# Masked cross attention: exponentials of four units added pairwise on VectorE, one denominator product for each pair

### What does this kernel compute?

```python
logits = jnp.einsum('bhqd,bhkd->bhqk', q, k) / jnp.sqrt(jnp.asarray(dh, q.dtype))
neg = (1.0 - mask.astype(q.dtype)) * -1000000000.0
logits = logits + neg[:, None, :, :]
attn = jax.nn.softmax(logits, axis=-1)
attn = attn * group_prob[:, None, :, :]
out = jnp.einsum('bhqk,bhkd->bhqd', attn, v)
```

### What was edited?

In each batch the units 6, 7, 24 and 25 become summed units. After weighing such a unit, VectorE adds to its exponentials, in place in `e_ring`, those of the unit two before it (the same head half of the chunk before). Units 4, 5, 22 and 23 then have no denominator product; that of the summed unit, which now waits for VectorE's addition in place of ScalarE's exponential, stands for both. ScalarE's exponential that takes over the slot of the unit two before waits for that addition too.

```diff
+        SUMMED = (6, 7, 24, 25)
...
                             pe.wait_ge(v_out, G0 + b * GPB + c // CPG + 1)
-                            if masked:
-
-                                pe.wait_ge(exp_out, n + 1)
+                            if masked and t + 2 not in SUMMED:
+
+                                if t in SUMMED:
+                                    pe.wait_ge(weighted_out, n + 1)
+                                else:
+                                    pe.wait_ge(exp_out, n + 1)
                                 for j in range(4):
                                     nc.tensor.matmul(
...
                                 act.wait_ge(mixed_out, n - 3)
+                            if masked and (u - 2) % NU in SUMMED:
+
+                                act.wait_ge(weighted_out, u - 1)
                             nc.scalar.activation(e_ring[:, k, :, :].rearrange("p (r c) t -> p r (c t)", r=2),
...
                                 dve.wait_ge(mixed_out, u - 3)
-                            nc.vector.tensor_tensor(g_ring[:, k, :, :], e_ring[:, k, :, :], bcast(gpT[:, b % 2, c, :], 1, 8),
-                                                    ALU.mult).then_inc(weighted_out, 1)
+                            weighted = nc.vector.tensor_tensor(g_ring[:, k, :, :], e_ring[:, k, :, :],
+                                                               bcast(gpT[:, b % 2, c, :], 1, 8), ALU.mult)
+                            if t in SUMMED:
+
+                                weighted = nc.vector.tensor_tensor(e_ring[:, k, :, :], e_ring[:, k, :, :],
+                                                                   e_ring[:, (u - 2) % 4, :, :], ALU.add)
+                            weighted.then_inc(weighted_out, 1)
```

### What does the profiler show before the change?

One profiled execution on the slowest core, in us unless ns is written; L12 is line 12 of the kernel. 1 busy time (PEld: TensorE's weight loads), 2 busy tenths in 40 slices (PEclk: granted clock), 3 DMA queues, 4 the chain that ended last, 5 costly groups with the idle time before them and its releaser, 6 DMA issues. The chain is left out here.

```text
span 742.3 us, 18347 instructions
## 1 busy us (share of the span) xinstructions
PE 604.1 (81%) x7793; PEld 363.6 (49%) x7793; DVE 365.4 (49%) x615; ACT 384.8 (52%) x478; POOL 12.8 (2%) x30
## 2 busy tenths in 40 slices
PE   2859999999999963699399986499899999443697
PEld 1525545554554532367396654255455454222465
DVE  1548879988988961222451554323233321242144
ACT  1447876776778730444023222388787889321221
POOL 2000000000000000000100001000000000010000
PEclk9969999999999995899789996799999999865699
DMA  3593985786504006650000002865666522004100
GB/s 97 114 169 74 202 210 103 185 204 100 101 31 59 2 2 161 205 192 1 0 2 1 1 4 71 160 113 89 99 101 114 103 57 34 3 18 133 37 1 14
DMA packets 54677, 62.48 MB, mean 84 GB/s; under 512 B 10217, under 2 KB 36545, under 8 KB 53569
## 3 DMA queue, kind: packets, MB, share of 16 engines
q1 hardware_dynamic: 54592, 61.27, 39.0%
HBM read 50.50 MB, written 10.75 MB: 83 GB/s over the span
## 5 line engine op out<-in xcount | busy, mean ns | idle before, releaser
L1073 DVE TENSOR_TENSOR xa_g_ring<-xa_e_ring,xa_gpT 128x1024 f32<-128x1024 f32 x128 | 153.5, 1221 | 31.7 <-ACT xa_e_ring L942 28.5
L942 ACT ACTIVATE xa_e_ring<-banks,xa_neg 128x1024 f32<-128x1024 f32 x128 | 140.9, 1113 | 32.4 <-PE banks L784 31.8
L942 ACT ACTIVATE xa_e_ring<-banks 128x1024 f32<-128x1024 f32 x128 | 122.7, 1030 | 26.2 <-PE banks L784 26.2
L784 PE MATMUL banks<-xa_q_blocks,xa_kstack 64*128 64x256 f16 x1024 | 101.9, 279 | 2.9 <-ACT xa_e_ring L942 2.0
L808 PE MATMUL banks<-xa_e_ring,xa_v 128*9 128x128 f32 x2048 | 80.2, 275 | 0.3 <-issue 0.3
L808 PE MATMUL banks<-xa_g_ring,xa_v 128*8 128x128 f32 x2048 | 80.3, 275 | 0.0
L799 PE MATMUL banks<-xa_e_ring,den_ones 128*9 128x256 f32 x1024 | 80.2, 385 | 0.0
L808 PEld LDWEIGHTS banks<-xa_g_ring,xa_v 128*8 128x8 f32 x2048 | 56.4, 91 | 28.1 <-issue 0.8
L784 PEld LDWEIGHTS banks<-xa_q_blocks,xa_kstack 64*128 64x128 f16 x1024 | 30.2, 95 | 69.3 <-issue 39.4
L808 PEld LDWEIGHTS banks<-xa_e_ring,xa_v 128*9 128x9 f32 x2048 | 43.6, 90 | 27.5 <-issue 27.2
L1030 DVE SCALAR_TENSOR_TENSOR xa_k<-banks,xa_bk,xa_k 128x512 f16<-128x512 f32 x32 | 24.0, 751 | 57.3 <-ACT xa_k L906 57.0
(11 more groups left out here) (291 smaller groups left out, 746.4 us busy)
## 6 DMA issues: line engine op xcount, KB each, us to landing
xa_kstack<-k_scratch SPq DMA_DIRECT2D x128, 128.0 KB, 5.6
xa_ctx_rows<-in_ctx_dram SPq DMA_DIRECT2D x32, 256.0 KB, 5.5
k_scratch<-xa_k SPq DMA_DIRECT2D x32, 256.0 KB, 2.3
xa_gp<-in_fside_BxSxS_dram SPq DMA_DIRECT2D x16, 256.0 KB, 4.5
xa_mask_rows<-in_mask_BxSxS_ik_dram SPq DMA_DIRECT2D x4, 1024.0 KB
xa_next_rows<-in_mask_BxSxS_ik_dram SPq DMA_DIRECT2D x4, 896.0 KB
ret_lam_scratch<-ret_lam SPq DMA_DIRECT2D x4, 512.0 KB, 4.0
ret_lamw<-ret_lam_scratch SPq DMA_DIRECT2D x4, 512.0 KB, 5.0
```

The source lines that it names most:

```text
L784: last = nc.tensor.matmul(bank[2 * (u % AHEAD) + half][:, rr * 2 * P:(rr + 1) * 2 * P], cols(kstack[rows, b % 2, 2 * hf + rr, :], c, P), q ...
L942: nc.scalar.activation(e_ring[:, k, :, :].rearrange("p (r c) t -> p r (c t)", r=2), banks[:, 2 * h:2 * h + 2, :], ACT.Exp, bias=cols(neg, ...
L1073: nc.vector.tensor_tensor(g_ring[:, k, :, :], e_ring[:, k, :, :], bcast(gpT[:, b % 2, c, :], 1, 8), ALU.mult).then_inc(weighted_out, 1)
```

### How fast was the old version?

| | before |
|---|---|
| time, median of 3 runs | 742.68 us |
| the profiled execution's own time | 743.97 us |
| its span | 742.3 us |
| TensorE matmul busy | 604.1 us (81%), 7793 instructions |
| VectorE busy | 365.4 us (49%), 615 instructions |
| ScalarE busy | 384.8 us (52%), 478 instructions |
| weighing (L1073), 128 instructions | 153.5 us, 1221 ns each |
| masked exponentials (L942), 128 instructions | 140.9 us, 1113 ns each |
| denominator product (L799), 1024 instructions | 80.2 us, 385 ns each |
| value product, masked (L808), 2048 instructions | 80.3 us, 275 ns each |
| mean granted TensorE clock | 0.917 of full speed |

### What happened to the run time?

Slower: a run takes 1.2% more time than it did.

The changed kernel takes 754.68 us (median of 6 runs, 751.29 to 755.73) where the kernel before takes 745.60 us (median of 6 runs, 741.46 to 750.52, the three earlier ones among them): a ratio of 1.0115, 95% interval 1.0068 to 1.0163. It is 1.15% slower.

A forecast was written before the change was run, and what follows sets the result against it. TensorE (216.5 us busy) and VectorE (195.1) share the bound in the 224 us masked stage. Four places near -0.1, two at +1.2, two at -0.4 sum to +1.2 us, so 743.9 us, range 738.0 to 749.5.

The forecast's parts named there:

- The work moved: Masked cross attention: 16 denominator products at 0.44 us, 7.0 us, leave TensorE; 16 additions, 19 us, go to VectorE.
- The gain eaten at the places without the comparison: Four places: TensorE reaches the side transposes 0.88 us sooner, but VectorE's addition delays the values; near -0.1 us each.
- Units 4 to 7 of the two batches with the mask comparison at +1.2 us each: TensorE already waits 1.03 us for the values there; unit 6's addition adds its 1.2 us to that wait.
- A gain of 0.4 us at each place of the last batch: Last batch has no side-matrix transposes waiting for values, so its two places may gain 0.4 us each.
- No other cost: Outside the eight places the forecast was 0; its sum of +1.2 us had only the places.
- The prediction's strongest way to be slower: VectorE, over 95% loaded, never regains its lead; eight places cost about 1 us each, 750.7 us; slower overall had 0.35.

### Why was the prediction wrong?

The prediction said 743.9 us, no change beyond 0.3%, range 738.0 to 749.5. The changed kernel takes 754.68 us, 1.15% more than before. The main cause: VectorE's 16 additions of 1217 ns each stand in its fixed order ahead of results that TensorE waits for. With the additions alone left out, and products, waits and order as changed, the kernel took 744.58 us, 10.1 us less; in the traces the last masked unit starts 12.0 us later than before with the additions and 0.4 us later without them.

A unit is one chunk of 128 keys for half of the heads, and a place is four neighbouring units: two that lose their denominator product and two that get an addition. Each of the four batches has two places, units 4 to 7 and 22 to 25. The forecast was +1.2 us in all, the trace shows +12.0. Of the 10.8 us between them, some 2.9 lie in the two places beside the mask comparison, 3.5 in the two of the last batch and 4.9 outside all places, where the forecast had nothing; the other four places came out 0.4 us better.

- **The work moved: right.** 16 x 0.44 = 7.0 us of TensorE's time were to go and 19 us of VectorE's to come. All but one of the dropped products move the next value product 0.43 to 0.44 us earlier (at unit 22 of the last batch TensorE waited 0.58 us for VectorE's weighing instead), and the additions took 19.5 us. The Trainium skill, "VectorE: DVE Perf Modes", section on the TRN2 errata, has a float32 `tensor_tensor` addition of N elements at (N + 151) / 0.96 ns, an estimate of 1224 ns for these 1024; the trace agrees (1217 ns).
- **The gain eaten at the places without the comparison: right.** VectorE's addition stands there ahead of the operation that completes the next batch's values, for which TensorE's transposes of the side matrix wait. Forecast was -0.1 us for each of four places; the trace has +0.02, -0.37, -0.11 and -0.36 us.
- **Units 4 to 7 of the two batches with the mask comparison at +1.2 us each: the right mechanism, mis-sized; the first step that failed.** Here VectorE compares mask rows for 2.28 us just before, and the forecast added the addition's 1.2 us to TensorE's wait. The addition did delay the transposes, counted from unit 3, by 1.13 us. But the place ends at +2.66 and +2.65 us, and +2.58 and +3.66 in a second trace; what the forecast left out is the clock. Dropping two products brings TensorE earlier to a result that comes later, so its wait grew from 1.03 to 3.04 us; the granted clock fell to 1.2 GHz behind it, and unit 6's value product took 1.09 instead of 0.62 us and the transposes of context rows behind it 1.11 instead of 0.66. What ran at this clock makes the other 1.5 us of the place. With these two places as before, the kernel took 748.69 us, 6.0 us less than with all eight. With the comparisons moved away, the same places gained 1.08 us each at an undisturbed clock, though the two later places of these batches then cost 1.61 and 0.44 us; the whole kernel fell 2.6 us by the medians, and its last masked unit starts 7.1 us earlier in the trace. With the additions of units 6 and 24 put behind the values, the kernel fell 3.4 us. The Trainium skill, "TensorE: Matmul & The Clock Gate", section "What's actually happening", describes two clock levels of which the slower one is the default and activity releases the faster; the trace agrees: the lower clock came behind the wait, with 0.83 granted on average over 117 to 127 us.
- **A gain of 0.4 us at each place of the last batch: wrong in sign.** They cost 1.24 and 1.42 us, and 0.79 and 1.42 in the second trace, which lacks the 1.04 us pause of the first inside unit 6. With little else between the units, VectorE's 1.22 us for a unit hardly outruns TensorE's 1.31 us, so there is no lead to spend on a second 1.22 us: TensorE stood 0.75 and 0.89 us ahead of the two denominator products of units 24 and 25. Without the additions the same places gained 0.26 and 0.35 us.
- **No other cost: wrong.** In the changed kernel TensorE pauses inside groups of matmuls, with no releaser that the profile shows: 4.5 us over the masked units in one trace and 2.3 in another, where two traces of the kernel before have none of over 0.3 us. One pause, of 1.5 and 1.7 us, lies behind the same matmul in both, and one lies near it in each of the four variants of the changed kernel that were run. The additions are not what brings them: without the additions the pauses still took 1.8 us. That the shorter TensorE program has them in these units is shown. What they wait for is not, and no run tried to move them; but after each of the 16 in these six traces TensorE went on 1.25 to 1.55 us after the end of a 16 KB load on the DMA queue that carries instructions, which fits a wait for its next instructions. The Trainium skill, "Runtime: NRT & Kernel Launch", section "Instruction fetch mechanics", says that an engine's instructions are brought in by blocks while it runs; the trace agrees in so far as such loads of 16 KB run through the whole stage.
- **The prediction's strongest way to be slower** had each of the eight places cost about 1 us, 750.7 us in all, as VectorE never wins back its lead. That is what happened at the two places of the last batch alone; the two places beside the comparison carry 6.0 us by another way, and four cost nothing.

What stays open beside the pauses' cause: the traces put the last masked unit 10.6 to 12.0 us later, more than the 9.1 us between the medians; outside the masked units the two traces of the kernel before differ by 2.7 us.

Even without the additions the dropped products brought only 2.3 us of their 7.0 by the medians (interval of the ratio 0.992 to 0.999), and none in the trace's masked units: in batches 1 and 2 TensorE then waited 1.90 us for the values behind the comparison, so time taken from TensorE ahead of that wait only made the wait longer, and what the eight places gained, 2.5 us, was lost again outside them, 1.8 us of it in pauses.

### What carries over to other kernels?

Where engines run in a fixed order a few units apart, a sum of busy times does not price moved work: look at each place for what stands next in the receiving engine's order and who needs it first. Work added ahead of a result that another engine already waits for costs nearly its whole length (here 1.13 of 1.22 us), and work removed from an engine just ahead of a wait is worth nothing. Where a wait of TensorE grows, ask whether the matmuls behind it will run at half clock: behind the wait of 3.04 us that came to 1.5 us more.

### What was not expected of the hardware?

- A TensorE wait of 3.03 to 3.04 us for the values was followed each time, in two traces and two batches, by matmul groups at 1.2 GHz; one of 0.82 us was not. Of two waits of 1.90 us in the kernel without additions, one was followed by a granted clock of 1.00 (over 112 to 122 us) and the other of 0.83 (over 174 to 184 us). With the additions behind the values both waits of 1.90 us, each with a second one of 0.24 us close behind, were followed by the lower clock.
- Pauses of 0.6 to 1.7 us in the middle of a group of matmuls, with no input that the profile shows them to wait for, came at the same instruction in two executions of one program, and in the same units of neither trace of the program before, with 128 more matmul instructions. The 16 such pauses in the six traces of that program and its variants all ended 1.25 to 1.55 us after a 16 KB load on the instruction queue did.
